# Local-attention stage: the feed-forward's first sequence prepared among the last attention chunks, the second layer's weights and tables made by GpSimd

**Profiler page.** One profiled execution on the slowest core, in us unless ns is written; L12 is line 12 of the kernel. 1 busy time (PEld: TensorE's weight loads), 2 busy tenths in 40 slices (PEclk: granted clock), 3 DMA queues, 4 the chain that ended last, 5 costly groups with the idle time before them and its releaser, 6 DMA issues. The chain is left out here.

```text
span 3848.0 us, 95186 instructions
## 1 busy us (share of the span) xinstructions
PE 3526.3 (92%) x25840; PEld 2444.1 (64%) x25841; DVE 3224.2 (84%) x10948; ACT 2886.8 (75%) x6075; POOL 1983.8 (52%) x2284
## 2 busy tenths in 40 slices
PE   7999859679999999999999995999998989999997
PEld 5777648545555555555555554777776567777755
DVE  6888556669898989898989985999997789999876
ACT  2333435589999999999999975999996479999834
POOL 1323337635454545454545555777773167777612
PEclk9999979889999999999999997999999999999998
DMA  1000111200000000000000000000000000000001
GB/s 32 11 10 11 45 67 51 78 12 2 7 2 7 2 7 3 6 3 6 3 6 3 3 1 25 1 0 0 0 0 12 0 7 0 0 0 0 0 0 44
DMA packets 58048, 45.11 MB, mean 12 GB/s; under 512 B 7389, under 2 KB 51490, under 8 KB 57762
## 3 DMA queue, kind: packets, MB, share of 16 engines
q1 hardware_dynamic: 53282, 34.06, 3.0%
q0 software_dynamic: 4608, 9.45, 0.9%
HBM read 30.38 MB, written 13.11 MB: 11 GB/s over the span
## 5 line engine op out<-in xcount | busy, mean ns | idle before, releaser
L270 PE MATMUL bank<-a_hid,a_w_f 128*128 128x512 f32 x1024 | 523.9, 594 | 0.0
L924 ACT ACTIVATE l_pb<-l_sm,l_nmx,l_rs 128x128 f32<-128x128 f32 x1024 | 494.3, 493 | 0.1
L380 ACT ACTIVATE a_hid<-bank,a_cols 128x512 f32<-128x512 f32 x512 | 347.3, 687 | 76.1 <-PE bank L46 74.9
L416 DVE TENSOR_SCALAR a_xn<-bank,a_mv,a_rstd 128x128 f32<-128x128 f32 x1024 | 347.8, 403 | 15.2 <-POOL a_rstd L500 5.9
L44 PE MATMUL bank<-a_x_lo,a_w_f_hi 128*128 128x512 f32 x512 | 343.4, 671 | 18.3 <-DVE a_x_lo L424 15.6
L500 POOL TENSOR_TENSOR a_rstd<-a_ve,a_mhalf 128x4 f32<-128x4 f32 x256 | 321.4, 1256 | 21.4
L498 POOL TENSOR_SCALAR a_ve<-a_mv 128x4 f32<-128x4 f32 x256 | 72.0, 281 | 447.0 <-DVE a_mv L75 447.0
L515 POOL TENSOR_TENSOR a_y<-a_att,xw_all 128x512 f32<-128x512 f32 x128 | 165.7, 1295 | 179.2 <-ACT a_att L398 179.2
L1021 DVE CUSTOM_DVE_ANT_0 l_sm<-bank,l_band 128x128 f32<-128x128 f32 x1024 | 234.0, 286 | 26.3 <-PE bank L797 21.9
L511 POOL TENSOR_TENSOR a_y<-a_ffo,xw_all 128x512 f32<-128x512 f32 x128 | 186.5, 1457 | 132.7 <-ACT a_ffo L386 132.6
L70 DVE BATCH_NORM_STATS2 a_st<-bank 128x6 f32<-128x128 f32 x1024 | 227.1, 284 | 22.4 <-PE bank L255 15.3
(11 more groups left out here) (303 smaller groups left out, 11288.2 us busy)
## 6 DMA issues: line engine op xcount, KB each, us to landing
l_xt<-in_L_attn_hidden_states SPq DMA_DIRECT2D x64, 64.0 KB, 1.8
x_tok<-xw_all SPq DMA_DIRECT2D x16, 256.0 KB, 2.3
gn_y<-y_tok SPq DMA_DIRECT2D x16, 256.0 KB, 2.9
a_w_f<-in_L_attn_Wf SPq DMA_DIRECT2D x16, 256.0 KB, 2.8
out_x<-n_xn SPq DMA_DIRECT2D x16, 256.0 KB, 2.3
ex_w<-in_L_ffn_W SPq DMA_DIRECT2D x8, 256.0 KB, 4.6
l_w_qkv<-in_L_ffn_wqkv SPq DMA_DIRECT2D x2, 768.0 KB, 4.2
ex_xin<-x_tok,src_all POOLq DMA_INDIRECT x72, 2.6
```

The lines of the kernel that those rows point to most:

```text
L270: return pe.matmul(bank[:, F, :], w_f2[:, f, :], hid[:, f, :], start=(f == 0), stop=(f == FT - 1))
L380: act.activation(hid[:, f, :], bank[:, H + f % 2, :], ACT.Gelu_apprx_tanh, bias=col_f1(b, f)).then_inc(h_done, 1)
L416: last = dve.tensor_scalar(dst[:, c, :], tiles(src)[:, c, :], mv[:, i, c, 0:1], rstd[:, i, c:c + 1], ALU.subtract, ALU.mult)
L924: a = act.activation(pb[:, c % 2, h, :], sm[:, h, :], ACT.Exp, bias=nmx[:, h:h + 1], scale=rs[:, cc, h:h + 1], accum_out=psum[:, c % 2, h: ...
```

**Old kernel.**

| | us |
|---|---|
| median of 3 timed runs | 3849.35 (3847.69 to 3850.32) |
| the profiled execution, its time | 3850.11 |
| its span | 3848.0 |
| busy: TensorE (PE) | 3526.3 (92%) |
| busy: VectorE (DVE) | 3224.2 (84%) |
| busy: ScalarE (ACT) | 2886.8 (75%) |
| busy: GpSimd (POOL) | 1983.8 (52%) |
| mean granted TensorE clock | 0.965 of full speed |

**Computes.**

```python
def _layer(x, wqkv, qs, ksc, wo, lg, lb, w1, b1, w2, b2):
    h = shift_token(x)                    # half of the features move by one token
    q, k, v = split(h @ wqkv)             # 8 heads of 64
    q = l2norm(q) * qs
    k = l2norm(k) * ksc
    q, k = rotary_xpos(q, k)              # tables of cosines and sines
    x = x + local_attention(q, k, v) @ wo # window 64
    h = shift_token(x)
    h = layernorm(h) * lg + lb
    a, g = split(h @ w1 + b1)             # 2 x 341
    return x + (a * gelu(g)) @ w2 + b2
for l in range(2):
    x = _layer(x, wqkv[l], ...)
```

**Patch.**

- The first sequence of the feed-forward is shifted, transposed, normalised and put through ScalarE (`hn`) between the steps in which the attention's pipeline drains; the loop over sequences then begins at 1.
- `w_1` is split by GpSimd in the last sequence's first two chunk steps instead of by VectorE between the loops.
- During the first layer's feed-forward GpSimd splits the second layer's `w_qkv` (sequences 2 to 4) and makes its tables (sequences 5 to 8); the first sequence of the second layer is shifted in the last feed-forward steps.
- The loop over the two layers is unrolled on VectorE and GpSimd.
- Loads are issued in another order, each weight with its own semaphore; the first `w_qkv` and the scales ahead of the 18 small rows.
- In the linear attention `w_f1` is split by GpSimd, at the end of the same step, instead of by VectorE.

```diff
@@ linear attention, VectorE, then GpSimd
-            if isinstance(n, int) and n == 4 and there[0]:
-                dve.wait_ge(w_f1_in, (blk + 1) * 16)
-                dve.tensor_copy(w_f1_hi[:, :], w_f1[:, :]).then_inc(w_hi_done, 1)
...
+            if isinstance(n, int) and n == 4 and has(blk, n, 0):
+                pool.wait_ge(w_f1_in, (blk + 1) * 16)
+                apart(pool, g)
+                pool.wait_ge(h_mm, part_done(at - 5, FT - 1))
...
+                pool.tensor_copy(w_f1_hi[:, :], w_f1[:, :]).then_inc(w_hi_done, 1)
...
+                pool.tensor_tensor(w_f1_lo[:, :], w_f1[:, :], w_f1_hi[:, :].bitcast(F32), ALU.subtract).then_inc(w_f1_split, 1)
@@ local part, SyncE
+        sp.dma_start(w_qkv[:, :, :], ...).then_inc(wq_in, 16)
+        sp.dma_start(qks[:, 0, :], ...).then_inc(sc_in, 16)
+        sp.dma_start(qks[:, 1, :], ...).then_inc(sc_in, 16)
         sp.dma_start(tab0[:, :, :, :], w["tab"]).then_inc(cst_in, 16)
...
+        sp.wait_ge(wa_split, 1)
+        load_qkv(1)
+        sp.wait_ge(tabs, 1)
+        load_scales(1)
+        sp.wait_ge(wb_split, 1)
+        load_1(1)
@@ TensorE
+                if isinstance(i, int) and (i, c) == (B, 2):
+                    pe.wait_ge(xn_done, sbase + (1 + START))
+                    transposes(1, lambda k: xn[:, k, :], [(k, k) for k in range(C)]).then_inc(u_mm, 1)
...
+            def first_shifted():
+                pe.wait_ge(y_done, sbase + (1 + START))
+                for c in range(C):
+                    mm = pe.transpose(bank[:, 0, c * P:(c + 1) * P], y[:, c * P:(c + 1) * P], ident[:, :])
+                mm.then_inc(t_mm, 1)
...
-            chunk_loop(pe, step_a, 3)
+            chunk_loop(pe, step_a, 3, after={(B, 0): first_shifted})
...
-            seq_loop(pe, step_b, 1)
+            seq_loop(pe, step_b, 2, first=1, drain=1)
@@ ScalarE, in step_a after the copy of the third chunk back
+                if isinstance(i, int) and (i, c) == (B, 2):
+                    normalised(sbase)
@@ VectorE
-        with dve.Fori(0, L_DEPTH) as l:
+        for l in range(L_DEPTH):
...
-            chunk_loop(dve, step_a, 4, last_apart=True)
-            dve.wait_ge(wb_in, (l + 1) * 48)
-            split(w_1[:, :], w_1_hi[:, :], w_1_lo[:, :], wb_split, 2)
...
+                    elif n + 1 == B and l + 1 < L_DEPTH:
+                        dve.wait_ge(t_mm, at + 2)
+                        shifted_tokens(0)
...
+            def first_shifted():
+                dve.wait_ge(hs_done, did(base + CHUNKS - 1))
+                shift_in(0, sbase)
+
+            def first_norm():
+                dve.wait_ge(t_mm, sbase + 2)
+                layer_stats(dve, g, bank[:, 0, :].rearrange("p (c d) -> p c d", c=C), st, mv, bn_done, sbase + 1, mv_done)
+                norm(0, sbase)
...
+            chunk_loop(dve, step_a, 3, last_apart=True, after={(B, 0): first_shifted, (B, 1): first_norm})
+            shift_in(1, sbase + 1)
+            step_a(B, 3)
+            rest_of_hn(sbase)
+            seq_loop(dve, step_b, 2, first=1)
@@ GpSimd
+            chunk_loop(pool, step_a, 1, last_apart=True, after={(B - 1, 0): first_weights_hi, (B - 1, 1): first_weights_lo})
...
+            if l + 1 < L_DEPTH:
+                for n in range(B):
+                    step_b(n)
+                    if 2 <= n < 5:
+                        products_weights(n - 2)
+                    if 5 <= n < 9:
+                        next_table(n - 5)
+                pool.wait_ge(ys_done, sbase + B + (1 + START))
+                shift_in(0, base + CHUNKS)
```

More of the change, by code:

```diff
@@ L476, in step @@
                 dve.tensor_copy(x1_hi[:, :], xw[:, k, :]).then_inc(x1_hi_done, 1)
-            if isinstance(n, int) and n == 4 and there[0]:
-                dve.wait_ge(w_f1_in, (blk + 1) * 16)
-                dve.tensor_copy(w_f1_hi[:, :], w_f1[:, :]).then_inc(w_hi_done, 1)
-                dve.wait_ge(w_hi_done, blk + 1)
-                dve.tensor_tensor(w_f1_lo[:, :], w_f1[:, :], w_f1_hi[:, :].bitcast(F32), ALU.subtract).then_inc(w_f1_split, 1)
             if there[6]:
@@ L515, in step @@
                 pool.tensor_tensor(y1[:, :], att[:, :], xw[:, seq(n, 3), :], ALU.add).then_inc(y1_done, 1)
+            if isinstance(n, int) and n == 4 and has(blk, n, 0):
+                pool.wait_ge(w_f1_in, (blk + 1) * 16)
+                apart(pool, g)
+                pool.wait_ge(h_mm, part_done(at - 5, FT - 1))
+                apart(pool, g)
+                pool.tensor_copy(w_f1_hi[:, :], w_f1[:, :]).then_inc(w_hi_done, 1)
+                pool.wait_ge(w_hi_done, blk + 1)
+                apart(pool, g)
+                pool.tensor_tensor(w_f1_lo[:, :], w_f1[:, :], w_f1_hi[:, :].bitcast(F32), ALU.subtract).then_inc(w_f1_split, 1)
         block_loop(pool, step)
@@ L537, in chunk_of, with chunk_loop @@
     return i + d // C, d % C
-def chunk_loop(eng, step, depth, last_apart=False):
+def chunk_loop(eng, step, depth, last_apart=False, after={}):
     for c in range(C):
@@ L546, in chunk_loop, with seq_loop @@
             step(i, c)
[L547 to L556, removed]
+    tail = [(B - 1, c) for c in range(C)] if last_apart else []
+    for at in tail + [(B, c) for c in range(depth)]:
+        step(*at)
+        if at in after:
+            after[at]()
+def seq_loop(eng, step, depth, first=0, drain=None):
+    for n in range(first, depth):
         step(n)
@@ L559, in seq_loop @@
         step(n)
-    for n in range(B - 1, B + depth):
+    for n in range(B - 1, B + (depth if drain is None else drain)):
         step(n)
@@ L646, in l1_local @@
     cst_in = sem("cst_in")
-    wa_in = sem("wa_in")
-    wb_in = sem("wb_in")
+    wq_in = sem("wq_in")
+    wo_in = sem("wo_in")
+    w1_in = sem("w1_in")
+    w2_in = sem("w2_in")
+    w_hi_done = sem("w_hi_done")
     sc_in = sem("sc_in")
@@ L734, in _ @@
     def _(sp):
+        sp.dma_start(w_qkv[:, :, :], w["wqkv"][0:1, :, :].rearrange("l p (t n) -> p (l t) n", t=3)).then_inc(wq_in, 16)
+        sp.dma_start(qks[:, 0, :], w["q_scale"][0:1, :].partition_broadcast(P)).then_inc(sc_in, 16)
+        sp.dma_start(qks[:, 1, :], w["k_scale"][0:1, :].partition_broadcast(P)).then_inc(sc_in, 16)
         sp.dma_start(tab0[:, :, :, :], w["tab"]).then_inc(cst_in, 16)
@@ L745, in _, with load_qkv, load_scales, load_o @@
                 sp.dma_start(rows[r + 6 + k:r + 7 + k, :], w[name][l:l + 1, :]).then_inc(rows_in, 16)
-        def load(l):
-            sp.dma_start(w_qkv[:, :, :], w["wqkv"][bass.ds(l, 1), :, :].rearrange("l p (t n) -> p (l t) n", t=3)).then_inc(wa_in, 16)
-            sp.dma_start(w_o[:, :, :], w["wo"][bass.ds(l, 1), :, :].rearrange("l (k p) n -> p (l k) n", p=P)).then_inc(wa_in, 16)
+        def load_qkv(l):
+            sp.dma_start(w_qkv[:, :, :], w["wqkv"][bass.ds(l, 1), :, :].rearrange("l p (t n) -> p (l t) n", t=3)).then_inc(wq_in, 16)
+        def load_scales(l):
             sp.dma_start(qks[:, 0, :], w["q_scale"][bass.ds(l, 1), :].partition_broadcast(P)).then_inc(sc_in, 16)
             sp.dma_start(qks[:, 1, :], w["k_scale"][bass.ds(l, 1), :].partition_broadcast(P)).then_inc(sc_in, 16)
[L753 to L758, removed]
+        def load_o(l):
+            sp.dma_start(w_o[:, :, :], w["wo"][bass.ds(l, 1), :, :].rearrange("l (k p) n -> p (l k) n", p=P)).then_inc(wo_in, 16)
+        def load_1(l):
+            sp.dma_start(w_1[:, :], w["w1"][bass.ds(l, 1), :, :].rearrange("l p n -> (l p) n")).then_inc(w1_in, 16)
+        def load_2(l):
+            sp.dma_start(w_2[:, 0:2, :], w["w2"][bass.ds(l, 1), 0:2 * P, :].rearrange("l (k p) n -> p (l k) n", p=P)).then_inc(w2_in, 16)
+            sp.dma_start(w_2[0:widths(2), 2, :], w["w2"][bass.ds(l, 1), 2 * P:L_HID, :].rearrange("l p n -> (l p) n")).then_inc(w2_in, 16)
+        load_o(0)
+        load_1(0)
+        load_2(0)
+        sp.wait_ge(wa_split, 1)
[4 more added lines that the diff above has]
+        load_1(1)
         sp.wait_ge(res_done, CHUNKS + START)
-        load(1)
+        load_o(1)
         sp.wait_ge(f2_mm, B + 1)
-        load_ff(1)
+        load_2(1)
     @block.tensor
@@ L862, in step_a @@
                     transposes(R0 + 1, lambda b: pb[:, c % 2, b, :], [(k, 4 + k) for k in range(4)]).then_inc(pt_mm, 1)
-            pe.wait_ge(wa_in, (l + 1) * 32)
+            def first_shifted():
[3 more added lines that the diff above has]
+                mm.then_inc(t_mm, 1)
             pe.wait_ge(wa_split, l + 1)
-            pe.wait_ge(x_done, sbase + START)
-            chunk_loop(pe, step_a, 3)
+            pe.wait_ge(wo_in, (l + 1) * 16)
+            pe.wait_ge(hn_split, sbase + START)
+            chunk_loop(pe, step_a, 3, after={(B, 0): first_shifted})
             def step_b(n):
@@ L891, in step_b @@
                 if in_range(n, 1):
+                    if isinstance(n, int) and n == 1:
+                        pe.wait_ge(w2_in, (l + 1) * 32)
+                        pe.wait_ge(res_done, base + (CHUNKS + START))
                     pe.wait_ge(x_done, at + (START - 1))
```

(92 more changed lines are left out.)

**Forecast.** No engine was taken to be at its limit; serial chains at the seams between loops bound the time. Gains 21 + 8 + 4 + 1 - 2 = 32 us gave 3817 us, between 3807 and 3830.

**Outcome.** Run time went down by 0.9%.

The changed kernel takes 3815.89 us (median of 4 runs, 3815.31 to 3817.65); the kernel before took 3849.74 us beside it (3847.69 to 3850.32). The ratio is 0.991, with a 95% interval of 0.9897 to 0.9922: faster by 0.9%, some 34 us.

A forecast was written before the change was run, and what follows sets the result against it.

The forecast's parts named there:

- largest term: After each layer's attention, last residual to feed-forward's first product: 9 us a seam, with the clock 21 us for two seams.
- the growth of the drains: Attention's drain grows by 1.3 us, as new transposes and activations stand ahead of attention's own in program order.
- gain in clock: Feed-forward's first products after each attention leave the low clock: up to 2.4 us more, 1.5 counted.
- Between the layers: Last feed-forward residual to next layer's first product, 9.0 us: split and shift done before, 8 gained; TensorE may still pay its jump.
- Start of the local part: Weights and scales land ahead of small rows; GpSimd's tables bound the first rotation, at about 2374 instead of 2377.61: 4 us.
- GpSimd's split of feed-forward's first weights: Two GpSimd instructions in its chain from the power to the keys cost 1 us a layer, 2 in all.
- For the linear attention: VectorE loses a pair of instructions in each of 8 blocks; ScalarE nearly without gaps, so 1 us gained in all.
- The feared 3 us of delay: Slower-kernel case: GpSimd's slower split holds back all 8 blocks' first product by 3 us, drains lengthen too; about 3861 us, slower 0.02.

**Why the prediction came close, and which of its steps were off.**

**The main cause: the first sequence's preparation left the seam.** Between attention's last residual and feed-forward's first product, the seam between the two loops of a layer, stood a chain of shift, transposes, statistics, normalisation and activations, 11.54 us from the residual's start in each of two layers. After the change it runs in the drain, while the last chunks leave attention's pipeline, and 1.03 us are left. With only this part put back the kernel took 3838.31 us (0.9962 of the kernel before, where the whole change reached 0.991), and the local part was 23.1 of the 34.0 us longer. The prediction's largest term was this one: 21 us for the two seams, with the growth of the drains and the gain in clock in it. Counted the same way, the trace gives 21.0 us for the seams and 4.2 for the feed-forwards behind them, less 4.0 for the drains: 21.2.

**The drain grew more than estimated, in part by its clock.** The prediction let each drain grow by 1.3 us, since the new transposes and activations stand ahead of attention's own in program order. It grew by 2.6 us in the first layer and 1.4 in the second. In the first layer the last products of attention ran at the low clock, 2.01 us for a group that takes 1.16 in the second, and the granted clock over the drain was 0.96 there against 1.00. This is not the preparation's doing: of two kernels with the preparation put back and the same code up to there, one shows 2.07 us for that group and a drain of 22.3 us at a clock of 0.92, the other 1.16 and 21.0 us at 1.00. Where that group took 1.16 us, the drain was 21.0 us without the preparation in it and 22.4 to 22.8 with it, so the preparation costs some 1.4 to 1.8 us, near the estimate. Why the clock falls in some of these drains is open.

**The chunk loops ahead of the drains were 2.0 and 2.8 us shorter, which no step of the prediction had.** Of the 2.8, some 0.7 go with the clock behind the seam between the layers: 0.67 before, 0.99 after in the 8 us behind the first product. Most of the rest is spread evenly. From the 9th to the 57th chunk, at one and the same instruction of GpSimd, the first layer took 409.0 us before and 407.4 after, the second 408.7 and 407.3, some 0.1 us for each sequence of four chunks. All four experiments show 407.3 to 407.5, so neither the first sequence's preparation, nor the place of the split and shift between the layers, nor TensorE's loop over layers is the cause. VectorE's and GpSimd's loops over layers stayed unrolled in all of them; no run put those back, so the cause stays open.

**The clock was a term of its own, and slightly larger.** The prediction counted 1.5 us a layer, of at most 2.4, for products that had run at the low clock behind the pause. Feed-forward became 1.8 and 2.4 us shorter. In the second layer all of that is its first step: 10.21 us to the second step's first product before, 7.70 after. With the preparation between the loops again but TensorE kept busy there by transposes of the identity, the products took 0.40 us instead of 0.63, the first steps 4.1 us less in both layers together, and the kernel 3829.61 us instead of 3838.31, of which some by chance in a drain ahead of these transposes. So some of the gain of closing a pause is TensorE's 2.4 GHz instead of 1.2 behind it. The Trainium skill, "TensorE: Matmul & The Clock Gate", section "Wait — 56ns, not 53.3ns?", gives 426.7 ns cold and 215.7 ns warm from start to start of 512-column matmuls. The trace agrees at the low clock, where two such starts lie 0.43 us apart before (3665.58 and 3666.01); at the high clock it shows 0.23 after (3632.99 and 3633.22), some 7% more, and the measurement decides.

**Between the layers: 6.0 us instead of 8.** The step took the 9.0 us from last residual to first product for work (the large weight's split and the shift) and left 1 us for TensorE's jump back to its loop's head. The jump was mis-sized: TensorE stands 3.07 us in "issue" there, idle time in which it waits for nothing that the profile shows. With TensorE's and ScalarE's loops unrolled as well, the pause was gone and the kernel took 3810.40 us. The work was mis-sized too. With split and shift put back between the layers but VectorE's loop left unrolled, the seam measured 5.31 us: of the 9.0 before, 3.7 went with VectorE's own jump back, and moving the work was worth 2.3 in the seam. It was not worth more because TensorE's jump then set the pace; with that gone too, the second layer's first product started 0.60 us ahead of the first layer's last residual. The Trainium skill, "Advanced Engine Details and Errata", section "Control Flow Timing", gives some 51 ns for a plain branch. The trace does not agree for these jumps across a whole layer's code, at 3.07 and 3.44 us; the measurement decides, and no run here separates the branch from whatever else passes in that time.

**Start of the local part: 2.3 us instead of 4, and by another path.** The prediction expected that weights and scales landing ahead of the small rows would leave GpSimd's rotary tables as the bound of the first rotation, at about 2374 us. The loads did land early, the large weight by some 2360.3 us (issued at 2355.75, at most 4.6 us to landing), but nothing started early for it. VectorE's split began at 2367.60 us, against 2367.57 before, because VectorE first copies the columns made from the small rows' transposes (2366.08, now later than the 2363.66 before), in program order. GpSimd stood idle for 16.89 us until VectorE had shifted the first tokens, as its program now splits these ahead of the tables. Its tables were ready at 2374.83 us instead of 2372.95, and the rotation, which waits for them, started at 2374.86. What was gained came from the shift standing ahead of the tables instead of behind them. So GpSimd's table is the last wait, as predicted, but not because it began early, and that the rotation came near the predicted 2374 us is luck.

**Two small terms.** For GpSimd's split of feed-forward's first weights, 2 us were taken off. The pair takes 0.75 + 1.65 us there against 0.51 + 0.87 on VectorE. In each layer's last sequence, where it now runs, the last five of the large weight's products that open its sets of three passes span 11.9 us from first to last instead of 11.6, with or without the first sequence's preparation in the drain; that is 0.3 us a layer instead of 1, if all of it is this split, which no run undid alone. For the linear attention 1 us was counted: from its first to its last product on the split weight it took 1475.6 us before and 1473.9 after, but 1474.5 to 1476.3 in the four other runs of the same code, so no gain is shown. GpSimd's split there, 1.26 us against 0.69 for the second instruction, ends at 2128.12, before the activations' own part is ready, and so in all 8 blocks. The feared 3 us of delay in each did not come.

The terms as measured: the two seams with drains and clock 21.2, between the layers 6.0, start 2.3, chunk loops 4.8, the stages before the local part 0.5, and 0.3 lost behind. That makes 34.5 against a forecast of 32. The main mechanism was right; that the sum came so near is partly luck, as the chunk loops, which nobody had foreseen, covered the shortfalls at the layer seam and the start.

**What to carry to other kernels.**

Serial preparation between two pipelined loops is worth moving into the drain of the first, where engines wait anyway: 11.54 us of seam became 1.03 for some 1.4 to 1.8 us of longer drain, where the clock held. Before a seam's idle time is booked as work, look at what ends it: "issue" at the head of a loop was the jump here, and with the outer loop unrolled 3.07 us of it went on TensorE and 3.44 on VectorE without moving any work. A pause of TensorE is also paid for behind itself, in products at the low clock.

**What the runs showed of the hardware that was not expected.**

- The jump back of a loop as long as a layer cost 3.44 us on VectorE (before) and 3.07 us on TensorE (after).
- Transposes that nobody reads, put into a pause of some 10 us, kept the granted clock at 1.00 instead of 0.57 over the seam and took 4.1 us off the first steps behind the two seams. Where they themselves began at the low clock, 36 of them took 5.86 us instead of 4.09 and held back the first product, at 11.2 us behind the residual instead of 9.77.
- The same drain code ran at different clocks from one execution to the next: in two kernels alike up to there, the granted clock over the first layer's drain was 0.92 and 1.00, its last group of products took 2.07 and 1.16 us, and the drain itself 22.3 and 21.0 us.
- Identical code ahead of the local part ended between 2352.7 and 2357.3 us in the profiled runs, as much as several of the terms above.
